# First filter of a continuous-filter graph layer: plain fp32 in two row halves in place of a high and low split

## The edit

The split of the gaussians and of W1 is gone, with its buffers and semaphores. The first filter of a tile is two plain fp32 matmuls in place of four of fp32r: W1 on partitions 0 to 63 with the gaussians there, then the copy of W1 on partitions 64 to 127 with the gaussians there, each into its own half of the output. TensorE waits for the gaussians themselves.

```diff
-            def filter1(tile, buf):
-                for w, first in ((w1_high, True), (w1_low, False)):
-                    for u in range(2):
-                        if first:
-                            pe.wait_ge(low_done[u], tile + 1)
-                        last = nc.tensor.matmul(z_ps[:, buf, u * HALF:(u + 1) * HALF], w[:, :], parts[:, buf, u, :],
-                                                start=first, stop=not first)
+            def filter1(b, n, buf):
+                pe.wait_ge(gauss_done, PAIRS * b + n // 2 + 1)
+                for u in range(2):
+                    half = slice(u * M, (u + 1) * M)
+                    last = nc.tensor.matmul(z_ps[:, buf, u * HALF:(u + 1) * HALF], w1_sb[half, :], gauss[half, n % 4, :],
+                                            start=True, stop=True)
                 last.then_inc(z_ready, 1)
...
-            def split_low(tile, n, buf):          # GpSimd
-                pool.wait_ge(high_done, 2 * tile + 2)
-                nc.gpsimd.tensor_tensor(parts[0:M, buf, 1, :], gauss[M:2 * M, n % 4, :],
-                                        parts[M:2 * M, buf, 1, :].bitcast(fp32), ALU.subtract).then_inc(low_done[1], 1)
...
-            def split_high(b, n):                 # VectorE
-                dve.wait_ge(gauss_done, PAIRS * b + n // 2 + 1)
-                for u in range(2):
-                    own_half = slice(u * M, (u + 1) * M)
-                    nc.vector.tensor_copy(parts[own_half, n % 2, u, :], gauss[own_half, n % 4, :]).then_inc(high_done, 1)
-            def split_low(tile, n):
-                dve.wait_ge(high_done, 2 * tile + 1)
-                nc.vector.tensor_tensor(parts[M:2 * M, n % 2, 0, :], gauss[0:M, n % 4, :],
-                                        parts[0:M, n % 2, 0, :].bitcast(fp32), ALU.subtract).then_inc(low_done[0], 1)
...
                     slot(b, n)
                     filter2(t, buf)
-                    filter1(t + 2, buf)
+                    filter1(b, n + 2, buf)
```

More of the change, by code:

```diff
@@ L72, in gnn_kernel @@
     bf16 = mybir.dt.bfloat16
-    fp32r = mybir.dt.float32r
     ALU = mybir.AluOpType
@@ L105, in gnn_kernel @@
         w1_abs = sb("w1_abs", [P, M])
-        w1_high = sb("w1_high", [P, F], fp32r)
-        w1_low = sb("w1_low", [P, F], fp32r)
         b1_shift = sb("b1_shift", [P, 1])
@@ L135, in gnn_kernel @@
         gauss = sb("gauss", [P, 4, HALF])
-        parts = sb("parts", [P, 2, 2, HALF], fp32r)
         soft = sb("soft", [P, 2, 2 * HALF])
@@ L161, in gnn_kernel @@
         gauss_done = sem("gauss_done")
-        high_done = sem("high_done")
-        low_done = [sem("low_0_done"), sem("low_1_done")]
         z_ready = sem("z_ready")
@@ L281, in _ @@
             pool.drain()
-            for tile, buf in ((0, 0), (1, 1), (2, 0)):
-                split_low(tile, tile, buf)
-            pool.drain()
             rf_by_b2(0, FIRST_SLOTS)
@@ L288, in _ @@
                 for n in range(TILES):
-                    split_low(TILES * b + n + 3, n + 3, (n + 1) % 2)
                     others = n in (STEP_LOADED, SLOT_RF + 1, *QUARTER_STEPS)
@@ L412, in messages @@
                 slot(b, n)
-                dve.wait_ge(z_ready, t + 2)
-                split_high(b, n + 3)
                 for u in range(2):
@@ L440, in _ @@
             dve.wait_ge(weights_in, WEIGHTS)
-            own(nc.vector.tensor_copy(w1_high[:, :], w1_sb[:, :]))
-            own(nc.vector.tensor_tensor(w1_low[:, :], w1_sb[:, :], w1_high[:, :].bitcast(fp32), ALU.subtract))
             own(nc.vector.scalar_tensor_tensor(out=w1_abs[:, :], in0=w1_nat[:, :], scalar=-1.0, in1=w1_nat[:, :],
@@ L454, in _ @@
             nc.vector.tensor_scalar(z_safe[:, :], z_most[:, :], SAFE_Z, None, ALU.is_le).then_inc(flag_set, 1)
-            split_high(0, 0)
-            split_low(0, 0)
             normalise(0)
-            split_high(0, 1)
-            split_low(1, 1)
             take_x(first_ps, 1)
             take_rf(0, first_ps, 2)
-            dve.wait_ge(z_ready, 1)
-            split_high(0, 2)
-            split_low(2, 2)
             dve.wait_ge(flag_set, 1)
@@ L472, in _ @@
                         messages(t, b, n)
-                        split_low(t + 3, n + 3)
                         between(b, n)
@@ L666, in _ @@
             nc.tensor.matmul(bound_ps, z_bound[:, 0:1], ident[:, :], start=True, stop=True).then_inc(bound_row, 1)
-            filter1(0, 0)
+            filter1(0, 0, 0)
             transpose_x(0, first_ps)
-            filter1(1, 1)
+            filter1(0, 1, 1)
             pe.wait_ge(slot_done, 1)
```

## The program it belongs to

```python
h = jnp.maximum(_layernorm(x, axis=-1), 0.0)
# r = h, e = A = adj; B = 64, N = NAB = NF = 128, NG = 64
diff = e[:, :, :, None] - offsets
g = jnp.exp(coeff * diff * diff)
h = ssp(jnp.einsum('bijg,fg->bijf', g, W1) + b1)   # first filter, 64 -> 128
Wf = jnp.einsum('bijf,gf->bijg', h, W2) + b2       # second filter, 128 -> 128
rf = jnp.einsum('bjd,fd->bjf', r, Wa)
y = jnp.einsum('bjf,bijf->bif', rf, Wf * Am * Am)  # Am = A[:, :, :, None]
y = ssp(jnp.einsum('bif,df->bid', y, Wd1) + bd1)
x = x + jnp.einsum('bid,ed->bie', y, Wd2) + bd2
```

## The kernel as it stood

| | |
|---|---|
| time, median of 3 runs | 3498.06 us (3497.56 to 3498.95) |
| span of the profiled execution | 3495.5 us |
| granted TensorE clock, mean | 0.999 |
| TensorE matmuls busy | 3472.2 us (99%) |
| ScalarE busy | 3178.2 us (91%) |
| VectorE busy | 3090.5 us (88%) |
| GpSimd busy | 1539.8 us (44%) |

### Its profile

The page is one execution under the profiler, slowest core; times in us unless marked ns, Lnnn a source line. Parts: engine busy times, 40 slices in busy tenths (PEclk is TensorE's granted clock), DMA queues, the critical chain, the costliest instruction groups (busy, mean ns, idle before and its releaser), DMA issues.

```text
span 3495.5 us, 105411 instructions
## 1 busy us (share of the span) xinstructions
PE 3472.2 (99%) x37522; PEld 3050.4 (87%) x37522; DVE 3090.5 (88%) x5920; ACT 3178.2 (91%) x3209; POOL 1539.8 (44%) x1487
## 2 busy tenths in 40 slices
PE   8999999999999999999999999999999999999999
PEld 6888888888888888888888888888888888888887
DVE  7888888888888888888888888888888888888888
ACT  8999999999999999999999999999999999999998
POOL 4444444444444444444444444444444444444443
PEclk9999999999999999999999999999999999999999
DMA  5333333343333333333333333333333333333331
GB/s 132 76 75 89 87 76 76 78 91 82 75 81 83 87 76 75 89 85 77 76 77 91 83 75 79 83 89 76 75 89 84 79 76 76 89 86 75 77 84 42
DMA packets 69372, 283.99 MB, mean 81 GB/s; under 512 B 11376, under 2 KB 36208, under 8 KB 36336
## 3 DMA queue, kind: packets, MB, share of 16 engines
q1 hardware_dynamic: 69360, 283.85, 35.8%
HBM read 279.61 MB, written 4.19 MB: 81 GB/s over the span
## 4 chain that ended last, share of the span: by engine, by line
PE 99%; DVE 0%; DMA 0%; issue 0%; SPq 0%; POOL 0%; DVEq 0%; ACT 0%
PE filt_ps L601 53%; PE z_ps L589 27%; PE y_ps L621 15%; PE slot_ps L642 1%; PE slot_ps L631 1%; PE slot_ps L638 1%; PE y_ps L612 1%; PE slot_ps L628 0%; PE slot_ps L635 0%; DMA weights_sb<-weights 0%; DVE parts L400 0%; POOL parts L270 0%; DVE xn L327 0%; SPq L205 0%; DVE parts L406 0%
## 5 line engine op out<-in xcount | busy, mean ns | idle before, releaser
L270 POOL TENSOR_TENSOR parts<-gauss,parts 64x512 fp32r<-64x512 f32 x1027 | 1330.3, 1295 | 1724.3 <-DVE parts L400 1724.3
L601 PEld LDWEIGHTS filt_ps<-weights_sb,h 128*128 128x128 f32 x16384 | 1954.9, 192 | 85.6 <-issue 40.7
L601 PE MATMUL filt_ps<-weights_sb,h 128*128 128x128 f32 x16384 | 2014.4, 276 | 1.4 <-DVE rf L336 0.7
L518 ACT ACTIVATE soft<-z_ps,weights_sb 128x1024 f32<-128x1024 f32 x1025 | 1140.2, 1112 | 285.0 <-PE z_ps L589 268.8
L420 DVE TENSOR_TENSOR msg<-filt_ps,rf 128x512 f32<-128x512 f32 x2048 | 1342.8, 687 | 47.8 <-PE filt_ps L601 12.8
L555 ACT ACTIVATE h<-soft 128x1024 f32<-128x1024 f32 x1024 | 1077.5, 1052 | 12.2
L400 DVE CAST parts<-gauss 64x512 fp32r<-64x512 f32 x2054 | 864.0, 421 | 66.5 <-issue 18.1
L406 DVE TENSOR_TENSOR parts<-gauss,parts 64x512 fp32r<-64x512 f32 x1027 | 709.3, 691 | 32.1
L589 PE MATMUL z_ps<-parts,w_high 128*128 128x512 f32 x2052 | 731.1, 437 | 2.9 <-DVE parts L406 2.1
L589 PE MATMUL z_ps<-parts,w_low 128*128 128x512 f32 x2052 | 643.4, 395 | 0.0
L506 ACT ACTIVATE sq<-dist_wide,weights_sb 128x1024 f32<-128x1024 f32 x515 | 587.7, 1141 | 8.5 <-DMA weights_sb<-weights 8.0
(11 more groups left out here) (50 smaller groups left out, 513.3 us busy)
## 6 DMA issues: line engine op xcount, KB each, us to landing
dist_wide<-distances SPq DMA_DIRECT2D x516, 512.0 KB, 6.2
x_sb<-x_t SPq DMA_DIRECT2D x65, 64.0 KB, 1.8
adj_sb<-adj_t SPq DMA_DIRECT2D x65, 64.0 KB, 1.8
out_t<-out_sb SPq DMA_DIRECT2D x64, 64.0 KB, 1.6
weights_sb<-weights SPq DMA_DIRECT2D x1, 545.5 KB, 6.8
```

Of the source, the lines that this page charges most:

```text
L270: nc.gpsimd.tensor_tensor(parts[0:M, buf, 1, :], gauss[M:2 * M, n % 4, :], parts[M:2 * M, buf, 1, :].bitcast(fp32), ALU.subtract).then_inc ...
L518: nc.scalar.activation(soft[:, buf, :], z_ps[:, buf, :], ACT.Exp, bias=b1_col[:, 0:1]).then_inc(exp_done, 1)
L601: last = nc.tensor.matmul(filt_ps[:, u, c * F:(c + 1) * F], h[:, buf, k:k + N], w2_sb[:, :], start=True, stop=True)
```

## On the chip

Run time went up by 7.1%.

The changed kernel takes 3747.05 us (median of 4 runs, 3746.67 to 3748.48) against 3497.81 us: a ratio of 1.0711, 95% interval 1.0696 to 1.0726, slower. The forecast was 3458 us.

What follows compares the result with a forecast made beforehand. The prediction took TensorE to bound the kernel, busy 99% of the span. The first filter would go from 2.13 to 2.05 us per pair, saving about 40 us over 512 pairs: 3458 us, range 3385 to 3880.

Steps and rivals of the forecast that it cites:

- TensorE bounds the kernel, and taking the split away shortens nothing: Whole kernel: TensorE is busy 99% of the span; the removed VectorE and GpSimd splits are off the path, shortening no wait.
- The two halves run side by side: First filter: both plain fp32 row halves overlap, 0.85 us each, with some 0.03 us of offset between them.
- The main way to a slower kernel: First filter: only half overlaps, 2.86 us per pair, 0.73 more, ending at 3870 us; slower by over 0.2% had chance 0.37.
- The sum of the first filter: First filter on TensorE: 0.85 plus 0.15 plus 0.03, 1.03 us per tile, 2.05 per pair against 2.13 before.
- the price of the shape: First filter: entering and leaving row halves costs 0.15 us per tile, about 0.07 each, taken from the column-strip sums.
- The second term: First filter before the change: four 512-column matmuls hold TensorE 1.02 and 1.11 us, 2.13 us per pair of tiles.

## Looking back

### Why the prediction was wrong

**Main cause.** In the changed kernel each tile's first filter takes TensorE out of its full-array shape into row halves and back again, and this costs more than was charged. With one matmul of 128 columns per tile added to the kernel before, the kernel took 4128.9 us when that matmul used half of the rows and 3725.7 us when it used all of them: 403.2 us, or 0.394 us for each of 1024 round trips. In the trace of the changed kernel the steps add up to about the same. The first matmul after the entry starts 0.205 us and not 0.112 behind its forerunner (+0.093). Its weights, and those of the first matmul after the exit, load only with that matmul and not under the one before (+0.10 each; after the exit the first two matmuls start 0.213 us apart and not 0.111). At the exit the next group starts 0.519 us behind the last start, where the same plain fp32 over all rows has 0.429 (+0.09). That is 0.38 us. The Trainium skill, TensorEngine Tiling (Array Packing), section Tiling Modes, says that changing the tiling mode drains TensorE; the trace agrees with about 0.09 us at the entry and at the exit, and shows the uncovered weight load as a second part of the same size.

The time rose by 249 us and not by 403. Two halves side by side stream in 0.86 us (two instructions of 0.43 us), a little less than the 0.93 us of the four fp32r matmuls. And ahead of the sums over neighbours the kernel before already paid for a change of shape at the exit (0.327 us and not 0.234). Counted from 0.112 us behind the second filter's last matmul, a first filter ahead of a second filter (512 tiles) went from 0.93 to 1.25 us, one ahead of the sums (448 tiles) only from 1.03 to 1.15, and one ahead of the matmul that opens a sum (64 tiles) from 0.94 to 1.38.

**TensorE bounds the kernel, and taking the split away shortens nothing: right.** VectorE lost 1482 us of work and GpSimd 1376 us, and TensorE stayed on 99% of the chain.

**The two halves run side by side: right.** Their instructions start 7 ns apart. With the same plain fp32 over all 128 partitions, so that they can't, the kernel took 4302.1 us in place of 3747.1. The main way to a slower kernel that the prediction named was that the first half's second instruction holds up the other half, with 3870 us; that did not happen, although the time did land on the slower side.

**The sum of the first filter: wrong in two terms.** The step that failed is the price of the shape: the prediction put 0.15 us per tile on entering and leaving row halves, and a round trip cost 0.39. The 0.15 came from the sums over neighbours, which run in column strips: it is what their window, from their first start to the next group's start, holds beyond the streaming. Such a window leaves out the drain at the entry, which stands ahead of the first start (in the kernel before the sums begin 0.327 us behind the first filter's last matmul, but a second filter 0.234), and the uncovered weight load after the exit, which falls into the next group (there too a second filter behind the sums has 0.213 us between its first two matmuls). So about half of the price stood in the neighbours' windows. By its own window the changed first filter measured 2.12 us per pair of tiles, close to the 2.05 that was forecast.

The second term is the first filter's cost in the kernel before, taken as 2.13 us per pair from the same kind of window. The first fp32r matmul is recorded 30 ns behind its forerunner and not 112, so that window held about 0.16 us that belongs to the second filter. Put on one footing (from 0.112 us behind the second filter's last matmul to the start of the next group) the first filter took (1115.0 - 1024 x 0.112) / 512 = 1.95 us per pair before, 1115.0 us being the sum over the whole trace of the distances from that last matmul to the next group. After, it takes (1296.4 - 114.7) / 512 = 2.31, plus 0.10 within the second filter (53.4 / 512) and 0.03 where a graph's sum is opened (14.3 / 512), 2.44 us. The forecast was 2.05 against 2.13, a gain of 0.08; measured is a loss of 0.49, about 250 us over 512 pairs.

**What looked like the cause and was not.** The page puts 388.2 us of idle weight loading in front of the second filter down to VectorE's messages. The message had ended 0.26 us before such a load began. With the first filters of two tiles back to back it had ended 1.12 us before, and the load still came only with its matmul. With the first filter over all 128 partitions, where VectorE does the same work, the weights load 0.43 us ahead of their matmul.

**What stays open.** Doing the first filters of two tiles back to back, to halve the round trips, took 3737.8 us and not the expected 3590: one exit and one load saved 103 us, but the entry saved returned as the step from the second filter to the sums, the sums then waited 90 us for messages, and 15 us more came behind them from a wait whose cause is not shown. Whether another order keeps the 103 us was not tried.

### What to carry to other kernels

Price a change of the array's shape from the last start of the group before to the second start of the group behind, not by the group's own window: here a round trip into row halves and back cost 0.39 us, nearly half of the 0.86 us of streaming that it wrapped. Row halves pay where they replace full-array matmuls of half-empty rows (555 us here against zero padding), but they lost to the split into fp32r parts, whose four full-array matmuls take 0.93 us per tile and need no change of shape. Where many short groups of different shapes alternate on a saturated TensorE, count the changes first.

### What the runs showed of the hardware that was not expected

The two instructions of a plain fp32 matmul don't stand together when two row halves follow each other: the records have two instructions 7 ns apart and then two more 0.53 us later. They don't name the half, but one row-half matmul of 128 columns by itself has its two instructions 0.213 us apart, so each pair is read as one instruction of each half. The sums in column strips show this order already in the kernel before: four starts 7 ns apart, the next four 0.11 us behind. It spoke against the prediction's 3870 us before the change was made. The Trainium skill, TensorE: Matmul & The Clock Gate, Part 3 on row and column tiling, has matmuls in different tiles starting about 4 ns apart; the trace agrees in kind, with 7 ns.

An idle weight load can carry the name of an engine that was done before: here VectorE's message had ended 0.26 us ahead of the load. What held the load was the change of shape ahead of it: the added matmul of 128 columns had the load behind it start with its own matmul on half of the rows, and 0.11 us ahead of it on all rows.
